# Three weights and the first context rows turned inside the last tile of self attention

## The chip, the cores and the metric

One core of one Trainium2 chip runs the whole kernel. The metric is the device time of one execution in microseconds (us), the median of a few runs. The profile shows one execution by engine: TensorE (PE, with its weight loads as PEld), VectorE (DVE), ScalarE (ACT), GpSimd (POOL), and SyncE (SP), whose queue issues the DMAs of these stages.

## The reference, cut to what matters

```python
x = x + attn(layernorm(x), k, v)                 # self attention: 4096 tokens, 2048 keys, width 512
x = x + xattn(layernorm(x), ctx, ctx, Wq, Wk, Wv, Wo)   # cross attention, 16 heads, 1601 context rows, 4 batches
x = x + ffn(layernorm(x))                        # shared expert and 8 routed experts

def attn(q, k, v):            # q (4096 x 512) in 4 batches, k and v 2048 x 512
    scale = q[:, ::s // 4].reshape(b, -1)        # 4 rows of q give a factor for each of 2048 keys
    return softmax((q @ k.T) * scale) @ v
# xattn begins with k = ctx @ Wk.T + bk, v = ctx @ Wv.T + bv, q = Q @ Wq.T + bq
```

## The kernel before, in words

Matrices that TensorE multiplies at full accuracy are kept as a rounded "high" part and a "low" rest; `matmul3` (L44 to L46) makes one product of three matmuls. An operand that has to be turned goes the same way everywhere: four 128x128 transposes on PE into one PSUM bank, a copy on ACT that rounds (the high part), a subtraction on DVE (the low part).

**Self attention** (`self_attention`). First 16 tiles of K are turned and split (`turn_k`, `high_k`, `low_k`) in three PSUM banks `k_ps`, and 16 tiles of V are split without being turned (`high_v` on ACT; `low_v` on DVE for even tiles, POOL for odd ones, L230). K and V come in 32 loads of 256 KB through seven buffers `raw`; load m waits until the tile that lay in its buffer is done with (`load_raw`, L181). Then follow 32 tiles of 128 tokens. For tile t, PE makes the scores of tile t+1 against four banks of 512 keys (`score`), turns the probabilities of tile t in four groups (`turn_p`, L269), and multiplies them with V in four groups of 12 matmuls (`weigh`); DVE scales the scores (`scale_block`), takes the maximum (`row_max`, L399), makes the low parts and adds the result to x (`add`, L416); ACT makes the exponentials (`exp`, L326) and the high parts. The order on each engine is written out by hand. While K is being prepared, PE alternates: four K tiles, the scores of tile 0 against them, the next four. `high_n(1)` and `low_n(1)` split the normalized tile 1, without which `score(1, 0)` can't begin; `low_n(1)` stands on DVE behind `row_max(0)` and four `low_v`. `exp(0)` waits until all of V is split.

**Between the stages** (`context_keys_values`, `split_weights`). After a barrier, `split_weights` loads Wk, Wv and Wq (1 MB each, L607), turns them in 12 groups (L617) and splits them (L624, L630). After another barrier, a new block loads the biases bk and bv (L711, L713) and the context rows of the first two blocks of 384 keys, turns the first three groups of 128 rows (`turn`, L771; `high_c`, L821; `low_c`, L854), and then begins its loop over 4 batches of 4 blocks: `keys` (12 matmuls for each of four groups of heads, between which the following block's rows are turned) and `values`. DVE waits for both biases before it does anything in this block.

**Later stages** read what this block stored: `project_queries` with the split Wq (kept in the buffer `queries_1`), then the long `cross_attention`, `hidden_layers` and `experts`.

```python
                for i in range(KB):
                    turn_k(i)
                turn(0)
                for j in range(NB):
                    for i in range(KB * (j + 1), KB * (j + 2)) if j + 1 < NB else ():
                        turn_k(i)
                    pe.wait_ge(k_low, KB * (j + 1))
                    score(0, j)
```

## Time and profile before

| | us |
|---|---|
| median of 3 runs | 3995.33 (3993.66 to 4005.34) |
| the profiled execution, own time | 3998.95 |
| its span in the profile | 3997.1 |
| PE busy | 3799.2 |
| DVE busy | 2415.5 |
| POOL busy | 1486.7 |
| ACT busy | 1426.6 |

A timeline row gives the start of a group of like instructions, how long it took, engine, line, operation, the tile written and those read, and in brackets how long the engine sat idle before it and what released it. Engines run beside one another, so a group's time counts for the kernel only where the last engine to finish waits for it.

### The profile page before, as it was taken

What the parts mean: (1) busy time and instruction counts of PE and PEld (TensorE: products, weight loads), DVE (VectorE), ACT (ScalarE), POOL (GpSimd) and SP (SyncE); (2) the same over time, 40 slices, a digit from 0 to 9 for tenths busy, and PEclk for the clock granted to TensorE, in tenths of its full rate; (3) what the DMA queues carried; (4) which work ended last, traced back from release to release, by engine and by line L of the source; (5) the groups of instructions that cost most, each with busy time, mean ns of one, the idle gap of its engine ahead of it and who ended that gap; (6) DMA issues with size and microseconds to landing.
All of it is one profiled execution on the core that took longest, in us unless ns stands there. A gap on an engine that the chain in (4) does not pass through costs nothing. (4 is left out here: it accounts for less than half of the span.)

```text
span 3997.1 us, 63507 instructions
## 1 busy us (share of the span) xinstructions
PE 3799.2 (95%) x19001; PEld 2549.0 (64%) x19161; DVE 2415.5 (60%) x6240; ACT 1426.6 (36%) x1769; POOL 1486.7 (37%) x836
## 2 busy tenths in 40 slices
PE   8999999979987899999999999999999999987997
PEld 6888888868875554444454444444444778766885
DVE  6544444434447688888888888888887433324234
ACT  3122221123222345555554555545555212113332
POOL 1000000000012576666677666677764122220033
PEclk9999999989999999999999999999999999998999
DMA  4000000155554422221122222222202333327587
GB/s 153 32 31 31 31 31 31 34 178 182 189 156 162 113 53 56 55 49 32 41 49 55 56 55 56 55 53 55 55 20 82 122 135 118 106 88 273 165 305 272
DMA packets 224581, 381.59 MB, mean 95 GB/s; under 512 B 17449, under 2 KB 101961, under 8 KB 224333
## 3 DMA queue, kind: packets, MB, share of 16 engines
q1 hardware_dynamic: 197100, 309.73, 26.8%
q0 software_dynamic: 13120, 43.00, 2.9%
q10 hardware_dynamic: 14112, 25.70, 1.7%
q8 instruction: 137, 2.24, 0.2%
q14 instruction: 112, 0.91, 0.1%
HBM read 229.71 MB, written 148.66 MB: 95 GB/s over the span
## 5 line engine op out<-in xcount | busy, mean ns | idle before, releaser
L988 DVE CUSTOM_DVE_ANT_0 xf_unread<-xa_mx_ps,mask_q 128x402 bf16<-128x402 f32 x1984 | 1034.6, 574 | 293.3 <-PE xa_mx_ps L981 167.2
L1575 ACT ACTIVATE probs<-xa_scores 128x1024 f32<-128x1024 f32 (+1 forms) x416 | 417.5, 1024 | 417.6 <-PE xa_scores L1449 381.0
L1575 ACT ACTIVATE xa_probs<-xa_scores 128x1024 f32<-128x1024 f32 (+1 forms) x416 | 417.2, 1024 | 397.8 <-PE xa_scores L1449 358.9
L1410 POOL TENSOR_TENSOR xa_sums<-xa_sums,xa_probs 128x1024 f32<-128x1024 f32 x220 | 519.7, 2382 | 18.1 <-POOL xa_sums L1410 14.8
L1410 POOL TENSOR_TENSOR xa_sums<-xa_sums,probs 128x1024 f32<-128x1024 f32 x220 | 519.5, 2382 | 18.1 <-POOL xa_sums L1410 14.6
L1449 PE MATMUL xa_scores<-mask_t,ident_b 128*128 128x512 bf16 (+1 forms) x1505 | 500.1, 387 | 5.2 <-issue 0.2
L981 PE MATMUL xa_mx_ps<-xa_kp,queries 96*128 96x402 f32 x1024 | 364.5, 418 | 0.8
L981 PE MATMUL xa_mx_ps<-xf_kp,xf_qp 96*128 96x402 f32 x960 | 342.9, 419 | 4.1 <-DVE xf_maxima L988 3.7
L1443 PE MATMUL xa_scores<-xf_qp,xf_kp 97*128 97x512 f32 (+1 forms) x832 | 282.9, 421 | 21.4 <-ACTq L1597 13.3
L981 PEld LDWEIGHTS xa_mx_ps<-xa_kp,queries 96*128 96x128 f32 x1024 | 181.8, 189 | 169.5 <-DVE xf_maxima L988 107.8
L1443 PE MATMUL xa_scores<-queries,xa_kp 97*128 97x512 f32 (+1 forms) x832 | 285.5, 424 | 1.8 <-ACT probs L1575 1.8
L1449 PEld LDWEIGHTS xa_scores<-mask_t,ident_b 128*128 128x128 bf16 (+1 forms) x1664 | 122.8, 100 | 244.3 <-issue 211.6
L981 PEld LDWEIGHTS xa_mx_ps<-xf_kp,xf_qp 96*128 96x128 f32 x960 | 170.6, 189 | 164.7 <-DVE xf_maxima L988 105.7
L219 POOL TENSOR_TENSOR sa_rstd<-sa_var,sa_power 128x1 f32<-128x1 f32 x32 | 17.7, 552 | 663.6 <-DVE sa_var L378 663.6
L333 ACT ACTIVATE sa_pT_high<-sa_pT_ps 128x512 fp32r<-128x512 f32 x128 | 73.1, 597 | 524.2 <-PE sa_pT_ps L269 524.2
L44 PE MATMUL sa_o_ps<-sa_v_high,sa_pT_high 128*128 128x512 f32 x512 | 208.8, 408 | 2.7 <-DVE sa_pT_low L403 2.6
L44 PE MATMUL sa_scores<-sa_kT_high,sa_nT_high 128*128 128x512 f32 x512 | 204.6, 400 | 5.4 <-DVE sa_nT_low L386 5.4
L1443 PEld LDWEIGHTS xa_scores<-xf_qp,xf_kp 97*128 97x128 f32 (+1 forms) x832 | 148.8, 186 | 88.1 <-ACT xa_probs L1575 26.0
L46 PE MATMUL sa_scores<-sa_kT_high,sa_nT_low 128*128 128x512 f32 x512 | 201.2, 393 | 0.0
L46 PE MATMUL sa_o_ps<-sa_v_high,sa_pT_low 128*128 128x512 f32 x512 | 200.9, 392 | 0.0
L45 PE MATMUL sa_scores<-sa_kT_low,sa_nT_high 128*128 128x512 f32 x512 | 200.5, 392 | 0.0
L45 PE MATMUL sa_o_ps<-sa_v_low,sa_pT_high 128*128 128x512 f32 x512 | 199.8, 390 | 0.0
(355 smaller groups left out, 7385.8 us busy)
## 6 DMA issues: line engine op xcount, KB each, us to landing
ex_src<-sorted_in SPq DMA_DIRECT2D x78, 256.0 KB, 2.7
sorted_out<-ex_made ACTq DMA_DIRECT2D x78, 256.0 KB, 2.5
xf_kp<-kT_high SPq DMA_DIRECT2D x16, 800.5 KB
xa_kp<-kT_high SPq DMA_DIRECT2D x16, 800.5 KB
cxl_rows<-in_ctx SPq DMA_DIRECT2D x16, 768.0 KB, 5.4
values<-cxl_v SPq DMA_DIRECT2D x48, 256.0 KB
kT_high<-cxl_kT_high SPq DMA_DIRECT2D x12, 768.0 KB, 4.1
kT_low<-cxl_kT_low SPq DMA_DIRECT2D x12, 768.0 KB, 5.9
```

The costliest lines, as they stand in the source:

```text
L44: pe.matmul(out, lh, rh, start=start, stop=False)
L45: pe.matmul(out, lh, rl, start=False, stop=False)
L46: return pe.matmul(out, ll, rh, start=False, stop=stop)
L219: pool.tensor_tensor(rstd[:, :], var[:, :], power[:, :], ALU.pow).then_inc(root, 1)
L333: act.activation(pT[0][:, j * KB:(j + 1) * KB, :], pT_ps[j % 2][:, :, :], ACT.Copy).then_inc(pT_high, 1)
L981: return pe.matmul(out[:, 0:MKEYS], qp[0:MAXROW, j, first:first + P], kp[0:MAXROW, j, MFIRST[kb]:MFIRST[kb] + MKEYS], start=True, stop=True)
L988: return dve.tensor_tensor_reduce(out=unread[slot % 2][:, :], in0=scores[:, 0:MKEYS], in1=mask_q[:, half * QB + qt, MFIRST[kb]:MFIRST[kb] ...
L1410: pool.tensor_tensor(sums[pr][:, :, :], left[pr][:, :, :], right[pr][:, :, :], ALU.add).then_inc(pool_added, 1)
L1443: pe.matmul(scores[pr][0:keys, jj, :], kp[par][0:ROWS97, j, kt * P:kt * P + keys], qp[par][0:ROWS97, j, queries], start=True, stop=False)
L1449: last = pe.matmul(scores[pr][0:keys, jj, :], ident_b[0:keys, 0:keys], mask_t[0:keys, kt, queries], start=False, stop=True)
L1575: act.activation(prob[ring][pr][0:keys, :, :], scores[pr][0:keys, :, :], ACT.Exp, scale=SCALE).then_inc(exped, 1)
```

## The change: what it does

1. A new object `Opening` holds memory that outlives self attention: `queries` (32 KB a partition) and, until the context block ends, `weights` and `rows`. The turned K (`kT`) of self attention lies in `weights` and `queries`, the buffers `scaled` and `prob` in `rows`.
2. When the scores of the last tile are done, K is no longer needed. In the last tile, PE turns 15 more groups (`turn_last`): 12 of Wk, Wv and Wq, three of the first context block. They use the four banks of `scores`, `high_last` and `low_last` split them into the place of K. The loads of the weights go into `scale`, batches 0 to 2, and are issued after the store of tile 29; two loads of context rows (768 KB each) go into `scaled` and `prob` as these come free, ahead of the last store.
3. `split_weights` is gone, with its barrier, and the context block begins with its loop; its first three groups and both loads of rows are gone from it. Its biases are still loaded at its start.
4. At the start of self attention, PE turns K tiles 0 to 11 in one run, then makes `score(0, 0)`, then turns tiles 12 to 15. On DVE `low_n(1)` moves ahead of `row_max(0)`, behind `scale_block(0, 3)` and six `low_v`; on ACT `high_n(1)` moves from behind V tile 6 to behind V tile 13.
5. The buffers of the first unit's queries and of `queries_1` lie in `queries`; `nT` of `hidden_layers` uses the latter.

```diff
+    def turn_last(n):
+        if n == 0:
+            pe.wait_ge(scaled_to, NB * tiles + NB + 1)
+        if n < GROUPS_W and n % DC == 0:
+            pe.wait_ge(weights_in[n // DC], 16)
+        if n == GROUPS_W:
+            pe.wait_ge(rows_in, 16)
+        if n >= NB:
+            pe.wait_ge(last_low, n - NB + 1)
+        for dc in range(DC):
+            last = pe.transpose(last_ps[n % NB][:, dc, :], last_source(n)[:, dc * P:(dc + 1) * P], ident[:, :])
+        last.then_inc(last_turned, 1)
...
     # PE, one tile
     for j in range(NB):
         weigh(t, j)
         if j + 2 < NB:
             turn_p(t, j + 2)
+        for n in range(FULL) if ahead == 0 else ():
+            turn_last(FULL * j + n)
+    for n in range(FULL * NB, LAST_GROUPS) if ahead == 0 else ():
+        turn_last(n)
...
     # DVE, the end of the last tile: low_last 0 to 2 behind low_p(2), 3 to 5 behind low_p(3)
+    for n in range(2 * FULL, NB * FULL - FULL) if ahead == 0 else ():
+        low_last(n)
     add(t)
+    for n in range(NB * FULL - FULL, LAST_GROUPS) if ahead == 0 else ():
+        low_last(n)
...
     # SP
+    sp.wait_ge(scaled_to, NB * (tiles - S // P) + NB + 1)
+    for w, weight in enumerate(weights):
+        sp.dma_start(scale[:, w, :, :], weight.rearrange("(r p) n -> p r n", p=P)).then_inc(weights_in[w], 16)
     for t in (tiles - 2, tiles - 1):
         load_add(t)
+        if t == tiles - 1:
+            sp.wait_ge(exped, tiles + 2)
+            sp.dma_start(opening.rows[:, 0, 0:FULL, :], ...).then_inc(rows_in, 16)
+            sp.wait_ge(p_turned, NB * tiles + NB + 1)
+            sp.dma_start(opening.rows[:, 1, 0:FULL, :], ...).then_inc(next_rows_in, 16)
         store(t)
+    sp.wait_ge(next_rows_in, 16)
...
     # PE, start of self attention
-    for i in range(KB):
+    for i in range(3 * KB):
         turn_k(i)
-    turn(0)
+        if i == KB - 1:
+            turn(0)
     for j in range(NB):
-        for i in range(KB * (j + 1), KB * (j + 2)) if j + 1 < NB else ():
-            turn_k(i)
         pe.wait_ge(k_low, KB * (j + 1))
         score(0, j)
+        for i in range(3 * KB, 4 * KB) if j == 0 else ():
+            turn_k(i)
...
     # ACT
     for i in range(T1C):
         high_v(i)
-        if i == 6:
+        if i == T1C - 3:
             high_n(1)
...
     # DVE, start of self attention, from here on
     for j in range(NB):
         scale_group(0, j)
-    for i in range(KB, 2 * KB):
+    for i in range(KB, 3 * KB):
         low_k(i)
     for j in range(NB):
         scale_normal(0, j)
     scale_block(0, 0)
-    for i in range(2 * KB, 3 * KB):
+    for i in range(3 * KB, 4 * KB):
         low_k(i)
     normalize(1)
     scale_block(0, 1)
-    for i in range(3 * KB, 4 * KB):
-        low_k(i)
+    for i in (0, 2, 4):
+        low_v(i)
     scale_block(0, 2)
-    for i in (0, 2):
+    for i in (6, 8, 10):
         low_v(i)
     scale_block(0, 3)
+    low_n(1)
     row_max(0)
-    for i in (4, 6):
-        low_v(i)
-    low_n(1)
-    for i in range(8, T1C, 2):
+    for i in (12, 14):
         low_v(i)
...
     # the context block, SP (PE, ACT and DVE lose their three first groups likewise)
     sp.dma_start(k_bias[:, :], bk.rearrange("(c p) -> p c", p=P), ...).then_inc(bias_in, 16)
     sp.dma_start(v_bias[:, :], bv.partition_broadcast(P)).then_inc(bias_in, 16)
-    load(0, 0)
-    load(0, 1)
     for s in range(2):
         sp.dma_start(q_rows[s][:, :, :], x_rows[s]).then_inc(q_rows_in[s], 16)
...
     # the context block, DVE: PE's first instruction of the loop waits for cT_low
     dve.wait_ge(bias_in, 32)
-    dve.sem_inc(cT_low, 3)
+    dve.sem_inc(cT_low, 3 + TILES[0])
```

## Rows read from the trace of the kernel before

**Rows 1.** The page, part 1: busy time, share, instructions.

```profile
PE 3799.2 (95%) x19001; PEld 2549.0 (64%) x19161; DVE 2415.5 (60%) x6240; ACT 1426.6 (36%) x1769; POOL 1486.7 (37%) x836
```

**Rows 2.** Windows: PE, PEld, DVE, ACT, POOL busy, then PEclk, DMA share, GB/s.

```profile
810.00:815.00 5.00, 0.00 (x0) 0.00 (x0) 0.00 (x0) 0.00 (x0) 0.00 (x0) 0.63 0.57 146
815.00:820.00 5.00, 2.54 (x12) 2.54 (x13) 0.69 (x1) 1.13 (x2) 0.00 (x0) 0.50 1.05 397
...
840.00:845.00 5.00, 5.00 (x19) 4.90 (x19) 0.69 (x1) 0.81 (x2) 0.00 (x0) 0.50 1.00 385
```

**Rows 3.** Timeline of PE from the last tile to the first keys.

```profile
802.37 0.60 PE L269 MATMUL sa_pT_ps<-ident,sa_prob 128*128 128x128 f32 x4
802.72 0.48 PE L44 MATMUL sa_o_ps<-sa_v_high,sa_pT_high 128*128 128x512 f32 x1
...
808.07 0.39 PE L46 MATMUL sa_o_ps<-sa_v_high,sa_pT_low 128*128 128x512 f32 x1
817.46 7.41 PE L617 MATMUL cxw_banks<-ident,cxw_rows 128*128 128x128 f32 x48 [9.00 <-DMA cxw_rows<-in_L_xattn_Wk_w]
...
839.83 1.08 PE L771 MATMUL cxl_banks<-ident,cxl_rows 128*128 128x128 f32 x4 [1.67 <-DVE cxl_cT_low L854]
840.56 0.67 PE L44 MATMUL cxl_outs<-cxl_cT_high,cx_wk_high 128*128 128x384 f32 x1
```

**Rows 4.** Timeline of SP's queue, the same stretch and tiles 29 to 31.

```profile
771.66 0.36 SPq L172 DMA_DIRECT2D x<-sa_out  x1
...
795.53 0.43 SPq L168 DMA_DIRECT2D sa_x_add<-in_x  x1
...
827.63 0.37 SPq L711 DMA_DIRECT2D cxl_k_bias<-in_L_xattn_Wk_b  x1
828.04 0.51 SPq L713 DMA_DIRECT2D cxl_v_bias<-in_L_xattn_Wv_b  x1
```

**Rows 5.** Timelines of ACT and DVE in the last tile and the weights.

```profile
803.00 0.60 ACT L333 ACTIVATE sa_pT_high<-sa_pT_ps 128x512 fp32r<-128x512 f32 x1 [2.60 <-PE sa_pT_ps L269]
...
803.63 0.69 DVE L403 TENSOR_TENSOR sa_pT_low<-sa_pT_ps,sa_pT_high 128x512 fp32r<-128x512 f32 x1 [2.51 <-ACT sa_pT_high L333]
...
824.88 2.47 DVE L630 TENSOR_TENSOR queries<-cxw_banks,queries 128x512 fp32r<-128x512 f32 x4
```

**Rows 6.** DMA issues, 790 to 870: count, KB each, us from issue to landing.

```profile
probs<-x SPq DMA_DIRECT2D x2, 1024.0 KB, 10.8
...
cxw_rows<-in_L_xattn_Wq_w SPq DMA_DIRECT2D x1, 1024.0 KB, 10.0
...
cxl_v_bias<-in_L_xattn_Wv_b SPq DMA_DIRECT2D x1, 256.0 KB, 4.0
```

**Rows 7.** Timeline of PE in the first 60 us.

```profile
16.59 1.09 PE L252 MATMUL sa_pT_ps<-ident,sa_prob 128*128 128x128 f32 x4 [0.30 <-DVE sa_kT_low L421]
...
34.85 0.60 PE L244 MATMUL sa_nT_ps<-ident,sa_normed 128*128 128x128 f32 x4
...
40.85 0.79 PE L44 MATMUL sa_scores<-sa_kT_high,sa_nT_high 128*128 128x512 f32 x1 [5.40 <-DVE sa_nT_low L386]
...
51.86 1.03 PE L269 MATMUL sa_pT_ps<-ident,sa_prob 128*128 128x128 f32 x8
...
57.25 0.47 PE L44 MATMUL sa_o_ps<-sa_v_high,sa_pT_high 128*128 128x512 f32 x1 [1.15 <-DVE sa_pT_low L403]
```

**Rows 8.** Timelines of ACT, DVE and DMA issues in the first 60 us.

```profile
32.67 1.22 ACT L351 ACTIVATE sa_v_high<-sa_prob 128x512 fp32r<-128x512 f32 x2
...
34.31 1.77 DVE L426 TENSOR_TENSOR sa_v_low<-sa_out,sa_v_high 128x512 fp32r<-128x512 f32 x1
...
36.71 2.29 DVE L399 TENSOR_REDUCE sa_neg_max<-sa_scaled 128x1 f32<-128x2048 f32 x1
...
48.16 2.01 ACT L326 ACTIVATE sa_prob<-sa_scaled,sa_neg_max 128x2048 f32<-128x2048 f32 x1 [1.78 <-POOL sa_v_low L230]
...
sa_prob<-in_L_attn_v SPq DMA_DIRECT2D x10, 256.0 KB, 3.2
```

More of the change, by code:

```diff
@@ L105, in self_attention @@
         sb, ps, sem = allocator(ctx, nc, "sa")
-        kT = [sb(f"kT_{part}", [P, DC, T1], F32R) for part in ("high", "low")]
+        kT = opening.keys
         vs = [sb(f"v_{part}", [P, T1C, D], F32R) for part in ("high", "low")]
@@ L122, in self_attention @@
         scores = ps("scores", [P, NB, BANK])
+        last_ps = [scores[:, n, :].rearrange("p (c n) -> p c n", n=P) for n in range(NB)]
         nT_ps = ps("nT_ps", [P, DC, P])
@@ L526, with __init__ @@
 assert TILES_B == KT
+WIDE = max(KEYS) + 1
+class Opening:
+    def __init__(self, nc, late, early):
+        self.queries = late.enter_context(nc.sbuf_tensor("queries", [P, 2, GH, S], F32R, side="right"))
+        weights = early.enter_context(nc.sbuf_tensor("weights", [P, 4, DC, D], F32R, side="right"))
+        self.rows = early.enter_context(nc.sbuf_tensor("rows", [P, 2, 4, D], F32, side="right"))
+        self.keys = [weights[:, :, :, :].rearrange("p w c n -> p (w c n)").rearrange("p (c n) -> p c n", n=T1),
+                     self.queries[:, :, :, :].rearrange("p h j n -> p (h j n)").rearrange("p (c n) -> p c n", n=T1)]
+        self.first, self.second = self.queries[:, 0, :, :], self.queries[:, 1, :, :]
+        halves = self.second.rearrange("p j n -> p (j n)").rearrange("p (h c n) -> p h c n", h=2, n=D)
+        self.wq = [halves[:, part, :, :] for part in range(2)]
+        self.wk, self.wv = [[weights[:, 2 * w + part, :, :] for part in range(2)] for w in range(2)]
+        self.weights = [self.wk, self.wv, self.wq]
+        flat = self.first.rearrange("p j n -> p (j n)")
+        size = DC * WIDE
+        self.cT = [flat[:, part * size:(part + 1) * size].rearrange("p (c n) -> p c n", n=WIDE) for part in range(2)]
 class MaskPreparation:
@@ new lines, in store @@
+                def store(b, q):
+                    s = BLOCKS * b + q
+                    places = [one(out, b)[:, span(q)].rearrange("(c p) n -> p c n", p=P) for out in kT_out]
+                    parts = list(group_parts(b, q))
+                    sp.wait_ge(k_low, 4 * (s + 1))
+                    sp.sem_inc(carried, 1)
+                    for part, dst in enumerate(places):
+                        sp.dma_start(dst, words(kT[part][:, :, 0:KEYS[q]])).then_inc(k_stored, 16)
+                    sp.wait_ge(v_done, before(b, q) + TILES[q] + 1 + TILES_B)
+                    for dst, src in parts:
+                        sp.dma_start(dst, src).then_inc(v_stored, 16)
@@ L616, in _, with keys @@
                     for dc in range(DC):
[L617 removed]
+                        last = pe.transpose(banks[:, r % 2, dc * n:(dc + 1) * n],
+                                            rows[0:n, q % 2, r, dc * P:(dc + 1) * P], ident[0:n, 0:n])
                     last.then_inc(turned, 1)
+                def keys(b, q, following):
+                    s = BLOCKS * b + q
+                    for hd in range(DC):
+                        if following and hd < TILES[following[1]]:
+                            turn(*following, hd)
+                        pe.wait_ge(v_done, before(b, q) - max(TILES[q - 1] - 1 - hd, 0) + 1 + TILES_B)
+                        for dc in range(DC):
+                            last = matmul3(pe, outs[:, hd, 0:even(q)], [w[:, dc, hd * P:(hd + 1) * P] for w in wk],
+                                           [c[:, dc, 0:even(q)] for c in cT[q % 2]], dc == 0, dc == DC - 1)
+                        last.then_inc(k_made, 1)
@@ new lines, in values @@
+                def values(b, q):
+                    s = BLOCKS * b + q
+                    for r in range(TILES[q]):
+                        n, first = size(q, r), r * P
+                        pe.wait_ge(k_low, 4 * s + r + 1)
+                        for dc in range(DC):
+                            last = matmul3(pe, outs[0:n, r, :], [c[:, dc, first:first + n] for c in cT[q % 2]],
+                                           [w[:, dc, :] for w in wv], dc == 0, dc == DC - 1)
+                        last.then_inc(v_made, 1)
@@ L620, in _, with high_c @@
+                loops(pe, body)
             @block.scalar
             def _(act):
-                for n, (w, r) in enumerate(cases):
-                    act.wait_ge(turned, n + 1)
-                    act.activation(outs[w][0][:, :, r * P:(r + 1) * P], banks[:, n % BANKS, :, :], ACT.Copy).then_inc(high_done, 1)
+                def high_c(b, q, r):
+                    act.wait_ge(v_made, before(b, q - 1) + 1 + TILES_B)
+                    n, first = size(q, r), r * P
+                    act.wait_ge(turned, before(b, q) + r + 2 + TILES_B)
+                    act.activation(
```

468 lines of the change are left out of this document (211 added, 257 removed).

## The prediction

> **What bounds the kernel now.** I read the busy times first: TensorE is busy 3799.2 us of the 3997.1, the next engine 2415.5 [rows 1]. So the end is set by PE's work and by the places where PE stands still, about 200 us in all, and work added to another engine is free while PE has work of its own. Then I looked for the standstills around the change, in the timeline and the windows.
>
> At the handoff from self attention to the context block PE does nothing useful for long: its last product starts at 808.07 and the first key product at 840.56, and between them lie a wait of 9.00 us for the weights, 7.41 us of transposes, and the wait for context rows and their split [rows 3]. The bracket behind 817.46 names the load as what ended that idle time. The granted clock falls to 0.5, the lower level of 1.2 GHz, in this stretch, and is still 0.50 while the first keys are made from 840 to 845 [rows 2].
>
> At the start, before the first `weigh` at 57.25, PE waits mainly once: 5.40 us until 40.85 for the low part of normalized tile 1. That wait began when `turn(1)`, started at 34.85, was through [rows 7]. DVE makes that low part late, behind a row maximum of 2.29 us and V splits of which two, beside POOL, took 1.77 instead of about 0.7 [rows 8].
>
> **The handoff, step by step.** Zero is the end of PE's last product: 808.07 + 0.23 = 808.3 (products follow one another at 0.23).
>
> Loads. The weights are now issued behind the store at 771.66 [rows 4]. The third took 10.0 us when all three were issued together [rows 6], so they land by about 783; they are first turned after 799. The load of x for tile 30 stands behind these 3 MB in SP's queue and lands about 784; it is needed at 794. The context rows are issued behind 795.53 [rows 4]; if they took even as long as a 1 MB load in company, 10.8 us [rows 6], they would land at 807, ahead of their use. The second context load waits for the last turned probabilities, and the last store stands behind it; both are on their way by the time `add` is done. All this costs nothing; if the weights were late, each us would be one of PE.
>
> Added work on PE. Groups 0 to 8 stand ahead of the last product group. Four transposes push the next product back by 802.72 - 802.37 = 0.35 [rows 3]; nine groups cost 3.2, and one more change from transposes to products about 0.1. The last product now ends at 811.6 (812.3 if a group costs 0.43).
>
> The tail. Groups 9 to 14 have nothing to hide them. For one group the rows give 0.63 from PE's start to ACT's (802.37 to 803.00), 0.63 to DVE's (803.63) and 0.69 for DVE [rows 3, 5], 1.95 in all; DVE does one each 0.6 in a run (four in 2.47) [rows 5]. The `add` of about 0.75 on DVE lies inside the first group's 1.95. Group 9 is through at 1.95, 10 to 12 by 3.8, and 13, which waits for the bank of group 9, by 4.4, 14 by 5.0. So self attention ends at 811.6 + 5.0 = 816.6. Its last store, issued near 812.8, ends before that.
>
> The barrier. DVE ended at 824.88 + 2.47 = 827.35 and SP issued at 827.63 [rows 4, 5]: 0.3, so the new block begins at 816.9.
>
> What is late next: the biases. PE's first instruction of the loop waits for a semaphore that DVE raises only after both biases. The bias bv is issued 0.41 after the block's start and lands 4.0 later [rows 4, 6]: 821.3. With 0.2 for the two semaphores PE starts the loop at 821.5. Before, its first instruction in the loop (`turn` of the next block) was at 839.83 [rows 3]. The handoff gives 839.83 - 821.5 = 18.3 us. The padding on POOL takes 0.3 and hides under this wait.
>
> The Trainium skill, page "DMA: Bandwidth & Descriptors", section "Anatomy of one DMA — SWDGE (gpsimd) path", fits a DMA as 2.0 us fixed plus its bytes at 436 GB/s. Its estimate for the 256 KB of this bias is 2.6 us where the row shows 4.0 [rows 6]. By it the handoff would give 1.4 more, 19.7. I keep the row, since it is this very load.
>
> The clock. PE stands still from about 815 to 821.5. An idle time of 5.40 us was followed by products at half rate [rows 7], and so were the first keys before [rows 2]. So both kernels begin the loop at 1.2 GHz and I count no difference; if the clock stayed up, the 5 us at half rate would give back about 2.5.
>
> Inside the block: the two 1 MB loads of x rows and the mask are issued right behind the biases. The mask is wanted by DVE only after the first 20 us of products. Nothing.
>
> **The start.** Turns of K 8 to 11 now follow the one at 16.59 [rows 7], 0.85 each at the low clock, to 20.4. Then `score(0, 0)` to 23.2, turns of 12 to 15 with one wait for a bank to 25.6, and three scores of 2.75 each to 33.9. Before, `turn(1)` was at 34.85 [rows 7], so PE gains 0.95 by then. That alone is worth nothing, since PE goes on waiting for the low part of tile 1, whose chain is this. ACT ends K at 26.4 and V tile 0 is split on DVE at 31.5, behind `normalize(1)` and `scale_block(0, 1)`, which frees the buffer of V tile 7. Tiles 7 to 13 are issued from 31.6 to 34.0; the first lands 3.2 later [rows 8], the others each 0.65 on (256 KB at the 397 GB/s that these engines moved [rows 2]), the last at 38.1. ACT needs 0.6 for it [rows 8] and 0.6 for `high_n(1)`, to 39.4; `low_n(1)` is done at 40.1. DVE is free for it: its even V tiles to 10, two of them slowed to about 1.3 by POOL, and `scale_block(0, 3)` end at 38.8. Products start 0.7 earlier than at 40.85.
>
> Then `turn_p(0, 0)` stands at 51.15 for 51.86 [rows 7]. `exp(0)`, at 48.16 before [rows 8], needs V tile 15 and the row maximum; DVE ends these at 43.6, so it starts near 43.7. DVE then has `normalize(2)` and the first scale blocks done while PE still makes scores, where before it did them from 50.4 on and the first low part came too late: the 1.15 ahead of 57.25 [rows 7] goes. `weigh(0, 0)` stands at 55.2 instead of 57.25. The start gives 2.0 us. Bounds: each us by which V tile 13 is late is one us of PE. A loss of 1, if ACT gets it at 41; a gain of 3.7, if the V splits don't slow one another.
>
> **Loop and later stages.** The tile loop's instructions are the same in other places of memory; so are the queries and `nT` later. I count zero. A price for this has no row. Below nothing there is no reason either way; above, one per cent of the 23.4 us between the stores at 771.66 and about 795.1 [rows 4] would be 0.23 a tile, 7 us in all.
>
> **The sum.** 18.3 + 2.0 = 20.3. The profiled execution took 3998.95 and the median is 3.6 lower, at 3995.33; counted from the median the forecast is 3975 us.
>
> **The rivals.** (a) The handoff gives less: 0.15. Either the bias waits for the 2 MB issued behind it (with them, all 2.25 MB at 397 GB/s take 5.7 and the load about 7.7, so 3.7 later), or the six tail groups run one behind another (6 x 1.95 = 11.7 for 5.0, so 6.7 later). For the first speaks that nothing of that size was issued so close behind it before; against it, that it is first in the queue. Against the second speak four free banks. Time 3979 to 3982. (b) The clock stays at 2.4 GHz through the handoff: 0.05, 3972. An idle time of some 6 us speaks against it. (c) At the start the moved `high_n(1)` waits for V and PE loses 1 instead of gaining 2: 0.12, 3978. For it speaks that seven V loads now stand before it; against it, that V begins earlier. (d) No change that can be told, the whole under 12 us: 0.07. It takes both delays of (a), or memory that slows the loop by a per cent, and time 3984 to 3990. (e) Slower: 0.03. The mechanism is the tile loop with its operands in other memory: it decides from (20.3 + 12) / 31 = 1.04 us a tile, 4.5 per cent, then 4007 and more. PE's rows alone leave no such room unless the products themselves slow down, and only addresses change.
>
> **How the numbers follow.** The forecast, a gain of 18 to 22 us, has 0.58. Faster by over 0.3 per cent (12 us, about what a measurement of this kernel can tell from no change) is the forecast with (a), (b) and (c): 0.90; the same 0.07; slower 0.03. The range reaches down to (b) together with the start's upper bound (3972 - 1.7) and some 2 us of the spread between runs, 3968, and up to the larger delay of (a) together with (c), 6.7 + 3 above the forecast, 3985.
>
> **What the changed profile would show.** The transposes of the weights on PE between products of the last tile, 0.35 a group; the last DVE group some 5 us behind the last product; the context loop's first instruction at 819.5 (821.5, less the 2.0 won at the start), some 10 us behind the last product, with the load of bv as what is waited for; PEclk 0.5 there. At the start: PE's wait for `sa_nT_low` still about 5.5 us, ending near 40.1; the exponential at 43.7; no wait ahead of the first `weigh`, at 55.2. The prediction is wrong if weights or rows are waited for in the last tile, if V tile 13 is late, or if the tile loop takes other than its 23.4 us.

## The result and the profile after

The changed kernel takes 3988.88 us (median of 16 runs, 3984.75 to 3991.73), beside it the kernel before 3997.14: ratio 0.9978, interval 0.997 to 0.9986. It gained 8.3 us by the medians, 0.2 per cent, where 20 was forecast. The interval leaves out 1, but the gain is under the 0.3 per cent that the prediction took for the least that a measurement of this kernel can tell from no change. The profiled execution took 3987.95 with a span of 3986.1, 11.0 under the span of before. The loss lies in the step "Loop and later stages … I count zero".

The page's busy line, as in [rows 1]:

```profile
PE 3810.8 (96%) x19160; PEld 2544.4 (64%) x19161; DVE 2416.2 (61%) x6240; ACT 1425.4 (36%) x1769; POOL 1485.2 (37%) x836
```

TensorE is busy 11.6 us longer with the same work. That is a hint that something besides the waits changed, and no more: the trace of before holds 19001 matmul records beside 19161 weight loads, that of the changed kernel 19160, so part of the difference may be records that are missing.

**The handoff** came nearly as forecast. PE in the last tile and up to the first keys, the answer to [rows 3]:

```profile
805.83 1.47 PE L323 MATMUL sa_scores<-ident,sa_scale 128*128 128x128 f32 x12
807.06 0.48 PE L44 MATMUL sa_o_ps<-sa_v_high,sa_pT_high 128*128 128x512 f32 x1
...
818.26 0.39 PE L46 MATMUL sa_o_ps<-sa_v_high,sa_pT_low 128*128 128x512 f32 x1
818.49 1.47 PE L323 MATMUL sa_scores<-ident,sa_scale 128*128 128x128 f32 x12
819.80 1.96 PE L323 MATMUL sa_scores<-ident,rows 128*128 128x128 f32 x12
828.74 1.09 PE L810 MATMUL cxl_banks<-ident,rows 128*128 128x128 f32 x4 [6.99 <-DVEq L912]
829.48 0.67 PE L44 MATMUL cxl_outs<-queries,weights 128*128 128x384 f32 x1
```

Three groups of transposes take 807.06 - 805.83 = 1.23, 0.41 each. From the end of the last product (818.49) to the loop's first instruction (828.74) are 10.25 us, where before it was 839.83 - 808.3 = 31.5. With 3.7 for the nine groups ahead, the handoff gives 17.6 us. SP's queue, as in [rows 4]:

```profile
777.61 0.36 SPq L190 DMA_DIRECT2D x<-sa_out  x1
778.18 0.39 SPq L224 DMA_DIRECT2D sa_scale<-in_L_xattn_Wk_w  x1
...
802.25 0.45 SPq L229 DMA_DIRECT2D rows<-in_ctx  x1
...
823.72 0.37 SPq L750 DMA_DIRECT2D cxl_k_bias<-in_L_xattn_Wk_b  x1
824.51 0.34 SPq L752 DMA_DIRECT2D cxl_v_bias<-in_L_xattn_Wv_b  x1
```

DVE's last group, and the landing of the bias (as in [rows 5, 6]):

```profile
819.75 3.68 DVE L506 TENSOR_TENSOR queries<-sa_scores,queries 128x512 fp32r<-128x512 f32 x6 [0.32 <-ACT queries L384]
```

```profile
cxl_v_bias<-in_L_xattn_Wv_b SPq DMA_DIRECT2D x1, 256.0 KB, 3.9
```

DVE ends at 823.43, 4.94 behind the last product (forecast 5.0). The block begins 0.29 later (0.3), the bias is issued 0.79 behind its start (0.41) and lands 3.9 later (4.0). The clock fell as forecast; windows as in [rows 2]:

```profile
820.00:825.00 5.00, 1.65 (x12) 0.99 (x10) 3.43 (x6) 2.39 (x5) 0.31 (x3) 0.91 0.16 53
825.00:830.00 5.00, 1.26 (x6) 1.29 (x7) 0.00 (x0) 0.13 (x1) 0.00 (x0) 0.50 0.73 219
830.00:835.00 5.00, 5.00 (x20) 4.90 (x19) 1.31 (x2) 1.50 (x3) 0.00 (x0) 0.56 1.05 397
```

The key products that follow ran at half rate (0.32 us from one start to the next, later 0.17) for 5.05 us in the changed kernel and for 5.02 in the kernel before, so the clock makes no difference in this pair.

**The start** gave half of its 2.0 us. PE, as in [rows 7]:

```profile
33.47 0.60 PE L273 MATMUL sa_nT_ps<-ident,sa_normed 128*128 128x128 f32 x4
41.64 0.79 PE L44 MATMUL sa_scores<-weights,sa_nT_high 128*128 128x512 f32 x1 [7.57 <-DVE sa_nT_low L441]
...
56.11 0.47 PE L44 MATMUL sa_o_ps<-sa_v_high,sa_pT_high 128*128 128x512 f32 x1
```

ACT and DVE in the same stretch, as in [rows 8]:

```profile
34.28 1.29 ACT L406 ACTIVATE sa_v_high<-rows 128x512 fp32r<-128x512 f32 x2 [3.84 <-DMA rows<-in_L_attn_v]
37.10 0.63 ACT L406 ACTIVATE sa_v_high<-sa_out 128x512 fp32r<-128x512 f32 x1 [1.53 <-DMA sa_out<-in_L_attn_v]
...
40.28 0.58 ACT L368 ACTIVATE sa_nT_high<-sa_nT_ps 128x512 fp32r<-128x512 f32 x1
```

```profile
40.89 0.69 DVE L441 TENSOR_TENSOR sa_nT_low<-sa_nT_ps,sa_nT_high 128x512 fp32r<-128x512 f32 x1 [0.67 <-ACT sa_nT_high L368]
```

PE is ready earlier (33.47 for 34.85) and waits longer, 7.57 for 5.40. The low part ends at 41.58 where 40.1 was forecast: ACT stood idle 3.84 and 1.53 for V tiles, and the moved `high_n(1)` is behind all of them. The second of these waits is for V tile 9, and it begins on DVE. Tile 9 takes the buffer `out` of tile 2, whose low part DVE made until 33.24, so it was issued at 33.27 and landed 3.8 later:

```profile
31.46 1.78 DVE L481 TENSOR_TENSOR sa_v_low<-sa_out,sa_v_high 128x512 fp32r<-128x512 f32 x1
```

```profile
33.27 0.33 SPq L199 DMA_DIRECT2D sa_out<-in_L_attn_v  x1
```

From there ACT took about 0.65 for each of the tiles 9 to 13. That is part of rival (c). The first `weigh` still starts 1.14 earlier. The wait of 1.15 ahead of it is gone as forecast, but E4 below shows that most of the 1.14 is the clock of this execution.

**The tile loop** is where the rest went. Products of self attention by their operands between 100 and 700 us (count, then busy us and mean ns of one), of the kernel before:

```profile
L44 PE MATMUL sa_o_ps<-sa_v_high,sa_pT_high 128*128 128x512 f32 x400 | 163.3, 408 | 0.3 <-DVE sa_pT_low L403 0.3
L46 PE MATMUL sa_o_ps<-sa_v_high,sa_pT_low 128*128 128x512 f32 x400 | 156.9, 392 | 0.0
L45 PE MATMUL sa_o_ps<-sa_v_low,sa_pT_high 128*128 128x512 f32 x400 | 156.1, 390 | 0.0
L44 PE MATMUL sa_scores<-sa_kT_high,sa_nT_high 128*128 128x512 f32 x394 | 155.9, 396 | 0.0
L46 PE MATMUL sa_scores<-sa_kT_high,sa_nT_low 128*128 128x512 f32 x395 | 154.3, 391 | 0.0
L45 PE MATMUL sa_scores<-sa_kT_low,sa_nT_high 128*128 128x512 f32 x394 | 153.2, 389 | 0.0
```

The same of the changed kernel, where K lies in `weights` and `queries`:

```profile
L44 PE MATMUL sa_o_ps<-sa_v_high,sa_pT_high 128*128 128x512 f32 x396 | 161.6, 408 | 0.1
L44 PE MATMUL sa_scores<-weights,sa_nT_high 128*128 128x512 f32 x390 | 155.5, 399 | 0.0
L46 PE MATMUL sa_scores<-weights,sa_nT_low 128*128 128x512 f32 x391 | 155.1, 397 | 0.0
L46 PE MATMUL sa_o_ps<-sa_v_high,sa_pT_low 128*128 128x512 f32 x395 | 154.8, 392 | 0.0
L45 PE MATMUL sa_scores<-queries,sa_nT_high 128*128 128x512 f32 x390 | 154.4, 396 | 0.0
L45 PE MATMUL sa_o_ps<-sa_v_low,sa_pT_high 128*128 128x512 f32 x395 | 153.7, 389 | 0.0
```

Read the means: the products with V are the same (the three sum to 1190 and 1189), those with K went from 1176 to 1192. There are 16 such threes in a tile's scores, so 16 x 16 ns = 0.26 us a tile. The stores, one a tile, say the same. Two of them 24 tiles apart, of the kernel before and then of the changed one:

```profile
168.16 0.36 SPq L172 DMA_DIRECT2D x<-sa_out  x1
...
747.52 0.35 SPq L172 DMA_DIRECT2D x<-sa_out  x1
```

```profile
167.94 0.35 SPq L190 DMA_DIRECT2D x<-sa_out  x1
...
753.22 0.35 SPq L190 DMA_DIRECT2D x<-sa_out  x1
```

That is 579.36 / 24 = 24.140 us a tile and 585.28 / 24 = 24.387; 0.247 x 31 = 7.6 us. The sum 17.6 + 1.1 - 7.6 = 11.1 is what the loop's first instruction gained (839.83 - 828.74) and meets the 11.0 between the spans. All tile intervals below are made in this way.

How far such an interval can be trusted, the runs show themselves. Five executions with the places of E1 gave 24.166 or 24.167 (E1, E6, E7, E12, E13). Three with the places of the kernel before gave 24.140, 24.140 (E4) and 24.100 (E8). So a difference of 0.04 a tile says nothing, and one of 0.2 is clear. A total time given below without a ratio is that of a single execution, and such times scatter by as much as the loop's loss.

### The profile page after: what moved, and what is told of

Its sections match the earlier page's. It is cut to its first block and busy times, and to the rows that moved or that the text cites. A ratio compares the mean times of both kernels' runs of the same rounds, so it can differ in the third digit from the quotient of the medians.

```text
span 3986.1 us, 63658 instructions
## 1 busy us (share of the span) xinstructions
PE 3810.8 (96%) x19160; PEld 2544.4 (64%) x19161; DVE 2416.2 (61%) x6240; ACT 1425.4 (36%) x1769; POOL 1485.2 (37%) x836
## 5 line engine op out<-in xcount | busy, mean ns | idle before, releaser
L1482 PE MATMUL xa_scores<-mask_t,ident_b 128*128 128x512 bf16 (+1 forms) x1664 | 548.8, 387 | 0.0
L1443 POOL TENSOR_TENSOR xa_sums<-xa_sums,probs 128x1024 f32<-128x1024 f32 x220 | 519.2, 2380 | 18.1 <-POOL xa_sums L1443 14.3
L1013 PE MATMUL xa_mx_ps<-xf_kp,queries 96*128 96x402 f32 x960 | 342.8, 418 | 5.0 <-DVE xf_maxima L1020 3.6
L1476 PE MATMUL xa_scores<-queries,xf_kp 97*128 97x512 f32 (+1 forms) x832 | 283.3, 422 | 21.2 <-ACTq L1630 13.3
L1013 PEld LDWEIGHTS xa_mx_ps<-xf_kp,queries 96*128 96x128 f32 x960 | 170.8, 189 | 164.9 <-DVE xf_maxima L1020 108.2
L248 POOL TENSOR_TENSOR sa_rstd<-sa_var,sa_power 128x1 f32<-128x1 f32 x32 | 17.6, 550 | 674.2 <-DVE sa_var L433 674.2
L44 PE MATMUL sa_scores<-weights,sa_nT_high 128*128 128x512 f32 x512 | 205.2, 401 | 7.6 <-DVE sa_nT_low L441 7.6
L1476 PEld LDWEIGHTS xa_scores<-queries,xf_kp 97*128 97x128 f32 (+1 forms) x832 | 148.7, 186 | 88.0 <-ACT xa_probs L1608 26.0
L46 PE MATMUL sa_scores<-weights,sa_nT_low 128*128 128x512 f32 x512 | 203.8, 398 | 0.0
L45 PE MATMUL sa_scores<-queries,sa_nT_high 128*128 128x512 f32 x512 | 203.4, 397 | 0.0
```

The costliest lines, as they stand in the source:

```text
L44: pe.matmul(out, lh, rh, start=start, stop=False)
L45: pe.matmul(out, lh, rl, start=False, stop=False)
L46: return pe.matmul(out, ll, rh, start=False, stop=stop)
L248: pool.tensor_tensor(rstd[:, :], var[:, :], power[:, :], ALU.pow).then_inc(root, 1)
L1013: return pe.matmul(out[:, 0:MKEYS], qp[0:MAXROW, j, first:first + P], kp[0:MAXROW, j, MFIRST[kb]:MFIRST[kb] + MKEYS], start=True, stop=True)
L1443: pool.tensor_tensor(sums[pr][:, :, :], left[pr][:, :, :], right[pr][:, :, :], ALU.add).then_inc(pool_added, 1)
```

## The experiments

The places meant below are bytes within a partition, as the built program puts its tensors. K and V are the operands that stream through TensorE; the turned queries `nT` and the turned probabilities `pT` are loaded as its weights. In the kernel before, all of these start at multiples of 64 and K and `nT`, V and `pT` lie whole multiples of 512 apart. In the changed kernel the top of memory, from which `queries` and `weights` are laid out, is 32 off a multiple of 64, and K came to lie so. My first theory was this start. It seemed to explain the first runs, and it is wrong.

**E1, the start of K mended in the changed kernel.** `queries`, `weights` and `rows` lie 32 bytes lower (and, by a second pad, three tensors of the later stages 64 lower, which the loop doesn't touch):

```diff
+        late.enter_context(nc.sbuf_tensor("pad", [P, 8], F32, side="right"))
         self.queries = late.enter_context(nc.sbuf_tensor("queries", ...
```

> The changed kernel with 32 bytes of padding, so that the turned K, the split weights and the queries begin at a multiple of 64 bytes in every partition (after the change they begin 32 bytes beyond one; before it K began at one). Nothing else moves. Theory A (a 512-column operand that is streamed from an address 32 bytes off costs TensorE some 5 ns a matmul): a tile of self attention takes 24.14 us again instead of 24.39, self attention gives back 7 to 8 us, later stages 0 to 6 more: 8 to 14 us less than the changed kernel, 17 to 21 less than the one before. Theory B (the place high in the memory, or its neighbours, costs it): a tile stays at 24.39. Theory C (the handoff and the start gave less than forecast, and the loop's 0.25 us is of the new instruction order): a tile stays at 24.39.

The interval is 24.166, the time 3982.56 (ratio 0.9969, 0.9957 to 0.9981), the span 3980.9. The loop's loss is gone but for 0.026 a tile, with no instruction changed: where these tensors lie is what cost the 7.6 us. The time came out 6.3 under the changed kernel's, less than the 8 to 14 expected, so nothing speaks for a gain in the later stages.

**E2, E3, E5: K moved in the kernel before,** both parts by 32 bytes, the low alone, the high alone. This is E2's edit; in E3 the first pad stands ahead of the low part and the second behind it, in E5 they stand ahead of the high part and behind it.

```diff
+        sb("pad0", [P, 8])
         kT = [sb(f"kT_{part}", [P, DC, T1], F32R) for part in ("high", "low")]
+        sb("pad1", [P, 8])
```

> The kernel before with both turned K parts moved by 32 bytes, and the tensors behind them by 64. No instruction differs. Theory A: a tile takes 24.39 us instead of 24.14, the products with V are unchanged, the kernel is 7 to 8 us slower than before. Theory B: no change, since K stays at the low end of the memory. Theory C: no change.

> The kernel before with only the low part of K moved by 32 bytes. Theory A: only the 16 matmuls of a tile that stream it (one in three of the scores) are slower, so a tile takes 24.14 + 0.08 = 24.22 us. Theory B and C: 24.14. If what counts is that the two parts lie alike to one another, 24.39.

> The kernel before with only the high part of K moved by 32 bytes; the low part and V stay where they were modulo 64. Moving the low part alone cost 0.227 us a tile of the 0.273 that moving both cost, not the third that a price per matmul gives. Theory A1 (a change from an operand on a multiple of 64 to one off it costs, both ways, and one off it costs little by itself): about 24.36 us a tile again. Theory A2 (only the low part's place matters, because of its place beside what the other engines write): 24.14 to 24.19. Theory A (a price per matmul): 24.14 + 0.18 = 24.32.

Both parts: 24.413 a tile and 4002.59 us (1.0021, 1.0011 to 1.0031), so the loss appears in the kernel before with nothing else of the change. The low alone 24.367 (3996.55), the high alone 24.380 (3996.47): one part costs nearly what both do, which no price per matmul gives. And what I took for harmless: the second pad moved all that stands behind K by 64.

**E9, everything of self attention 64 bytes further,** one pad ahead of K.

> The kernel before with 64 bytes of padding ahead of K, so that every tensor of self attention lies 64 bytes on, K too, and still at a multiple of 64. In the three runs that shifted K by 32 bytes, all tensors behind it lay 64 on, so this is their control. Theory A2 (an operand of the scores that begins 32 bytes off a multiple of 64 costs some 0.23 us a tile, one part of K as well as both): 24.14 us a tile, as before. Rival D (the 64 bytes of the others did it, say of the turned tokens that are loaded as weights): 24.36 to 24.41.

24.127 (3999.11 us). I read it as a control that clears the 64 bytes behind K. It clears only a common shift.

**E11, V moved by 32,** and what stands behind it by 128.

> The kernel before with only V, both parts, 32 bytes on (the tensors behind it by 128). The products with V have the same form as the scores: 48 matmuls of 512 columns a tile. If the price is one of a streamed operand's place in general, a tile takes 24.36 to 24.41 us; if it is peculiar to the scores, 24.14.

24.580 and 4007.55 us: V costs as well, so it seemed. But the products with K rose too (1176 to 1191), though K had not moved. That row was the first against the theory.

**E14, K and V in place, the rest 128 further; E15, the same with V's low part 32 off.**

```diff
         vs = [sb(f"v_{part}", [P, T1C, D], F32R) for part in ("high", "low")]
+        sb("pad1", [P, 32])
```

> The kernel before, K and V where they are, and everything behind V 128 bytes further along: a control for the run in which V stood 32 bytes off and the rest 128. By the theory that only the operands that stream through TensorE count, the tile interval is 24.13 to 24.15. If what stood behind V made part of the 0.44, it is over 24.25.

> The kernel before with only the low part of V 32 bytes off a multiple of 64, the rest 128 further along. If each matmul pays for its own streamed operand, the low part, streamed once where the high part is streamed twice, costs a third of the 0.44 of both: 24.29. If one part off costs nearly what both cost, as with K (0.23 and 0.24 for one part, 0.27 for both), the interval is 24.5 to 24.6 and the per-matmul theory falls for V as it did for K.

E14 has every start at a multiple of 64 and takes 24.500 (3999.55 us). With that the theory of the start falls. E15, where V's low part also starts off, takes 24.387 (4001.66), less than E14.

**E16, K 16 bytes off.**

> The kernel before with both parts of K 16 bytes off a multiple of 32, and V and the rest 64 further along. If what costs is a start that is no multiple of 64 bytes, the tile interval is 24.38 to 24.42 as with 32 bytes. If it is something of the 32 alone, it is 24.14; if a start off 32 as well costs more, it is over 24.5.

24.413 (3996.60 us), the same as with 32: no price by the unit. Here too all that stands behind K had moved by 64.

**E17 and E18, the two accounts against each other.** Either everything 32 further, so that each start is off and the places to one another are kept; or K and V in place and only what is behind them 64 further.

```diff
+        sb("pad0", [P, 8])       # E17, ahead of kT
         kT = ...
         vs = ...
+        sb("pad1", [P, 16])      # E18 instead, behind vs
```

> The kernel before with every tensor of self attention 32 bytes further along: K, V and the turned queries and probabilities all start 32 bytes off a multiple of 64, and stand to one another as before. Theory of the start (an operand that doesn't start at a multiple of 64 bytes is dear): the tile interval is 24.5 or more, since K and V are off. Theory of the relative place (what counts is where the streamed operand, K or V, stands to the operand loaded as weights, the turned queries or probabilities): 24.13 to 24.15, as with everything 64 further along.

> The kernel before, K and V where they are, and everything behind V 64 bytes further along: the control for the runs with K 32 bytes off, in all of which the rest had moved by 64. Theory of the start: 24.14. Theory of the relative place: 24.3 to 24.5, since with 128 bytes it was 24.50 though every start stayed at a multiple of 64; then the 32 bytes of K were not what cost in the earlier runs.

E17, everything off 64:

```profile
L46 PE MATMUL sa_o_ps<-sa_v_high,sa_pT_low 128*128 128x512 f32 x400 | 156.7, 392 | 0.0
L44 PE MATMUL sa_scores<-sa_kT_high,sa_nT_high 128*128 128x512 f32 x395 | 156.3, 396 | 0.0
...
L46 PE MATMUL sa_scores<-sa_kT_high,sa_nT_low 128*128 128x512 f32 x395 | 154.3, 391 | 0.0
```

E18, K and V untouched:

```profile
L44 PE MATMUL sa_o_ps<-sa_v_high,sa_pT_high 128*128 128x512 f32 x385 | 158.3, 411 | 0.0
L44 PE MATMUL sa_scores<-sa_kT_high,sa_nT_high 128*128 128x512 f32 x395 | 157.8, 399 | 0.0
L46 PE MATMUL sa_scores<-sa_kT_high,sa_nT_low 128*128 128x512 f32 x396 | 156.4, 395 | 0.0
L45 PE MATMUL sa_scores<-sa_kT_low,sa_nT_high 128*128 128x512 f32 x395 | 155.7, 394 | 0.0
L45 PE MATMUL sa_o_ps<-sa_v_low,sa_pT_high 128*128 128x512 f32 x385 | 152.0, 395 | 0.0
L46 PE MATMUL sa_o_ps<-sa_v_high,sa_pT_low 128*128 128x512 f32 x384 | 151.3, 394 | 0.0
```

24.113 with every start off (3990.20 us), 24.593 with none off (4006.66); the kernel before, executed once beside them, took 3986.75. So a start off 64 costs nothing by itself, and what counts is how the tensors behind V lie to K and V. The products that got slower take K or V as streamed operand and `nT` or `pT` as weights, so I describe a kernel by the distance between these two. All of it together, with the weights' place less the streamed operand's in bytes over a multiple of 512, and the sum of the three mean ns:

| kernel | `nT` less K high, low | `pT` less V high, low | us a tile | K's three | V's three |
|---|---|---|---|---|---|
| before | 0, 0 | 0, 0 | 24.140 | 1176 | 1190 |
| E9, all +64 | 0, 0 | 0, 0 | 24.127 | 1175 | 1191 |
| E17, all +32 | 0, 0 | 0, 0 | 24.113 | 1176 | 1190 |
| changed | -96, -96 | 0, 0 | 24.387 | 1192 | 1189 |
| E1 | -64, -64 | 0, 0 | 24.166 | 1182 | 1187 |
| E2 | 32, 32 | 0, 0 | 24.413 | 1192 | 1191 |
| E3 | 64, 32 | 0, 0 | 24.367 | 1189 | 1189 |
| E5 | 32, 0 | 0, 0 | 24.380 | 1190 | 1191 |
| E16 | 48, 16 | 0, 0 | 24.413 | 1192 | 1191 |
| E18 | 64, 64 | 64, 64 | 24.593 | 1188 | 1200 |
| E14 | 128, 128 | 128, 128 | 24.500 | 1189 | 1201 |
| E11 | 128, 128 | 96, 96 | 24.580 | 1191 | 1203 |
| E15 | 128, 128 | 128, 96 | 24.387 | 1189 | 1191 |

Each column of sums follows its own pair of operands. Every kernel with both differences at 0 takes 24.10 (E8, below) to 24.14. With K's pair off it takes 0.23 to 0.27 more, E1 excepted, and with V's off as well another 0.11 to 0.23 (E14 less E15, E18 less E3). Two rows fit no simple rule: -64 in E1 is nearly free where 64 costs, and in E15 V's pair costs nothing though both of its differences occur among the dear ones. In E18 the sums account for 0.35 of the 0.45 a tile only. What E3 and E5 seemed to show of one part is now plain: in both the high part's pair was off.

One thing these pads don't separate: no run moves `nT` or `pT` alone. `scaled`, `prob` and the other tensors behind V moved with them. For `scaled` and `prob` the changed kernel and E10 help. In the changed kernel these two lie a multiple of 512 from K and 96 off V, and K's products were slow and V's were not; in E10 they lie 32 off K at no cost. For the rest it is argued, and so is whether it matters that PE loads `nT` and `pT` or that ACT and DVE write them.

**E10, only the rows buffer off 32,** on top of E1, since `scaled` and `prob` moved in the change as well; **E8, the large tensors of all stages at multiples of 64** in the kernel before, in case the later stages hide more of this.

> The aligned changed kernel (24.17 us a tile) with only the buffer of the scaled scores and the exponentials put back to 32 bytes beyond a multiple of 64, where the changed kernel has it; K stays aligned. Theory A2: 24.17. Rival R (what slows the tile in the changed kernel is this buffer, which DVE and ACT write while PE reads K): 24.39.

> The kernel before with a gap of 32 bytes ahead of every tensor of 4 KB a partition or more that would not begin at a multiple of 64. Self attention is as it was (its K and V are at one). Moved are among others the mask, the second queries and keys and the probabilities of cross attention, the split weights and one part of the context rows, and the operands of the query projection. Theory A: the later stages' matmuls of 512 columns gain 5 ns each where their streamed operand was off: up to 1664 with the mask and 832 with the second queries, 12 us, and about 4 in the two smaller stages: 5 to 16 us less than before. If a price exists only where two kinds of operand alternate, 0 to 8.

E10: 24.193 (3978.59 us), 0.03 from E1 and so no effect that can be told. E8: 24.100 and 3996.32 us, 1.0006 (0.9997 to 1.0014), no gain where 5 to 16 us were expected. It keeps the start, not the relative place, and so says nothing of the latter in the later stages.

**E4, the new order of the start alone,** in the kernel before.

> The kernel before with the new order of the start of self attention alone. By the forecast's walk 2.0 us less; by what the changed kernel's trace shows (first product with V at 56.11 for 57.25) 1.1 less, with PE's wait for the low part of tile 1 at about 7 us. A rival: the order is worth nothing by itself and the 1.1 us is the clock, which rose earlier in that one execution: 0 to -1.

3993.86, ratio 0.9998 (0.9989 to 1.0007):

```profile
42.17 0.80 PE L44 MATMUL sa_scores<-sa_kT_high,sa_nT_high 128*128 128x512 f32 x1 [7.51 <-DVE sa_nT_low L387]
```

The first `weigh` begins at 57.08 for 57.25: in these two executions the order of the start is worth 0.2 us. The 0.97 to the changed kernel's 56.11 is the clock, as the rival said, and not K's landing, which was later there (first turn at 6.20 for 5.71). The same turn of K in E4 and in the changed kernel:

```profile
16.20 1.09 PE L252 MATMUL sa_pT_ps<-ident,sa_prob 128*128 128x128 f32 x4 [0.56 <-DVE sa_kT_low L422]
```

```profile
16.47 0.63 PE L281 MATMUL sa_pT_ps<-ident,rows 128*128 128x128 f32 x4 [1.84 <-DVE queries L476]
```

From this turn to the last one of K are 9.19 us in E4 and 8.11 in the changed kernel; the granted clock from 45 to 50 was 0.73 and 0.91. The kernel before made its turn at 16.59 in 1.09 as well [rows 7], so it compares with E4 and not with the changed kernel.

**E13, the handoff alone,** with E1's pad and the old start.

> The changed kernel with the old order of the start, and with queries, weights and rows 32 bytes further along so that they begin at a multiple of 64 bytes: the handoff by itself. If the handoff is worth the 17.6 us that the marks of the two profiled executions give and the start little, as the start order alone measured (0.2 per cent at most), the tile interval is 24.14 to 24.17 and the time some 16 to 18 us under the kernel before, 3977 to 3980 against 3995. If part of it is given back later, by a clock that now falls elsewhere or by a slower context stage, the time is 3982 to 3986 with the same marks at the handoff.

3979.67 (ratio 0.9967, 0.9957 to 0.9978), interval 24.167, the loop's first instruction 10.6 us behind the last product. 14.3 us less than before by the medians, where 16 to 18 were expected and the marks of the profile give 17 (31.5 - 10.6 - 3.7); nothing says that part of it is given back at a definite place. Cross attention alone, from its first score to its last, took from 1714.8 to 1722.0 us in these kernels without its code being touched, so sums of single profiles are good to some 3 us.

**E6, the release of the loop ahead of the bias wait,** on E1. PE waits for a counter that DVE raises behind both biases without needing them.

```diff
-                dve.wait_ge(bias_in, 32)
                 dve.sem_inc(cT_low, 3 + TILES[0])
+                dve.wait_ge(bias_in, 32)
```

> The aligned changed kernel, with DVE raising the semaphore for PE's first context instruction before it waits for the two biases. No work differs. If the load of the bias is what PE waits for at the handoff (5.0 us from the block's start to PE's first instruction, of which 0.3 is the padding on POOL), PE begins the loop about 4.6 us sooner, 3.4 us after its last transpose instead of 8, and the kernel takes about 4.6 us less than the aligned one; if the clock also stays at 2.4 GHz over the shorter gap, up to 2.5 more. If something else is late next (the high part of the first keys on ACT needs the bias too), 0 to 2.

3981.12 (0.9973, 0.9963 to 0.9983). PE starts the loop 5.4 us behind the start of its last transposes where E1 took 9.0, but then waits 1.76 more at its first product: other starting counters still stood behind the loads in SP's queue and behind the wait on DVE. From last store to first product 8.6 for 10.1, 1.6 of the 4.6 expected. Of that the times show nothing: 12.5 us under the kernel before beside it, E1 12.3.

**E7, tile 1 split earlier at the start,** on E1: `high_n(1)` back behind V tile 6, and `low_n(1)` on DVE ahead of V tiles 8 and 10.

```diff
-                    if i == T1C - 3:
+                    if i == 6:
...
-                for i in (6, 8, 10):
-                    low_v(i)
+                low_v(6)
                 scale_block(0, 3)
                 low_n(1)
+                for i in (8, 10):
+                    low_v(i)
```

> The aligned changed kernel with the split of normalized tile 1 ahead: on ACT behind V tile 6 again, on DVE behind V tile 6 and the last scaled bank, with V tiles 8 and 10 and the row maximum after it. If PE's wait for that low part (7.57 us in the changed kernel) is set by the seven V loads that the change put before it, the wait falls to 1 to 2 us and the scores of tile 1 start near 35.5 instead of 40.7. The exponential then sets the end of the start, near 47: 3 to 5 us less than the aligned kernel. If V and the exponential are later by as much, nothing.

```profile
37.84 0.51 PE L44 MATMUL sa_scores<-weights,sa_nT_high 128*128 128x512 f32 x1 [2.43 <-DVE sa_nT_low L441]
```

From `turn(1)` to the first `weigh` 19.99 us for E1's 23.25: 3.3 less. But `turn(1)` itself came 2.4 later in this execution, so the first `weigh` is only 0.9 earlier (54.80 for 55.69). The median, 3980.78 (0.9968, 0.9955 to 0.9981), is 1.8 under E1's, within the spread. The rule in it: `low_n(1)` was held by `high_n(1)`, and that by V's loads.

**E12, all mends together:** E1's pad, E7's order, and every starting counter raised ahead of the bias loads on SP and the bias wait on DVE.

```diff
+                for st in rows_in:
+                    sp.sem_inc(st, 16)
+                sp.sem_inc(k_stored, 48)
+                sp.sem_inc(v_stored, 32)
                 sp.dma_start(k_bias[:, :], ...
```

> The aligned changed kernel with the split of tile 1 ahead (as in the run of that name) and with all the starting increments of the context block, on DVE and SP, ahead of the loads of the biases and of the wait for them. In the earlier run with one increment moved, PE waited 3.41 us for SP's increment behind the two bias loads and 1.76 us for DVE's second one behind the wait. If those are what is left, the first key product follows the last store of self attention by about 6 us instead of 8.5, and the kernel takes 3 to 4 us less at the handoff and 2 to 3 less at the start than the aligned one: 3975 to 3979 where the kernel before takes 3995. If ACT, which still needs the biases, holds PE back at the fifth group of keys, 1 to 2 us less is won.

3973.50 us (3971.07 to 3975.79), ratio 0.9943 (0.993 to 0.9957), span 3971.7: faster than both kernels, and a little more than expected.

```profile
812.49 1.96 PE L323 MATMUL sa_scores<-ident,rows 128*128 128x128 f32 x12
817.82 1.09 PE L812 MATMUL cxl_banks<-ident,rows 128*128 128x128 f32 x4 [3.37 <-SPq L753]
818.56 0.67 PE L44 MATMUL cxl_outs<-queries,weights 128*128 128x384 f32 x1
```

The first key product follows the last store, at 812.16, by 6.4 us (E1: 10.1), and stands at 818.56 for E1's 822.65. That is 4.1 of the 9.2 us between the two spans (3971.7 and 3980.9); most of the rest lies behind cross attention, where no edit reaches, and isn't explained. What is left at the handoff is the tail of turned groups and the barrier. By the table, 96 bytes ahead of V instead of E1's pad would bring both differences to 0 in the changed kernel. E1's 24.166 leaves no more than 0.03 to 0.07 a tile to win by that, and this wasn't tried.

## Why the prediction was wrong, step by step

- **Loads of weights and rows cost nothing:** right; PE waits for neither in the last tile.
- **Nine groups 0.35 each:** 0.41, 3.7 for 3.3.
- **Tail 5.0, barrier 0.3:** right (4.94, 0.29).
- **Bias issued 0.41 after the block's start, landing 4.0:** mis-sized by 0.4 in the issue, right in the landing. The Trainium skill, page "DMA: Bandwidth & Descriptors", section "Anatomy of one DMA — SWDGE (gpsimd) path", has a fit that gives an estimate of 2.6 us. It is a fit of DMAs that go through GpSimd, and this one goes through SP's queue; the row says 3.9, and the choice of the row held. In all the handoff gave 17.6 for 18.3. Rival (a) did not come: first in the queue, the bias kept its time with 2 MB issued 0.66 us behind it.
- **The clock:** right; 0.50 and 0.56 in the windows over the first keys, at half rate for 5.05 us as before for 5.02. Rival (b) did not come.
- **The start gives 2.0:** mis-sized. V's loads did not follow one another at 0.65 from 34.8 on: tile 9 was held until 33.27 by DVE's slow split of tile 2 and landed 3.8 later, so the low part was late by 1.5 and the wait grew. 1.1 in the profile, 0.2 alone in an execution with the clock of before (E4).
- **"Loop and later stages … I count zero":** the step that failed. It took an unchanged instruction in another place for an unchanged duration. It measured +0.247 a tile, 7.6 us, and of 20.3 forecast 11.1 stayed in the profiled pair, 8.3 in the medians. Rival (d) named this way and nearly this size ("0.23 a tile, 7 us in all") and gave it 0.07, with a time of 3984 to 3990 that holds the 3988.88; I had derived it as an arbitrary one per cent, and left most of its band out of the range, which ended at 3985. That the cause is where the tensors lie is shown from both sides: E1 takes the loss away in the changed kernel by 32 bytes, E2 and E18 bring it into the kernel before. In the kernel before it is the place of what stands behind V relative to K and V, not the start (E17, E18), and the table narrows it to the weight operand. For the changed kernel the finer rule is argued only. E1 changed the start and the distance (-96 to -64) together, and -64 is the one distance of K's that cost next to nothing. A cure by the distance alone wasn't run.

Open are the mechanism (nothing here shows what meets what inside the engine or the memory), why -64 is nearly free where 64 costs, and E15. On the difference between 11.1 at the marks and 8.3 by the medians no run decides; the spread between executions is of that size.

## What to carry to other kernels

A change that moves operands of the innermost product has a term of its own, even if no instruction changes: compare the mean of those products before and after, and price one per cent of the loop as a likely case when it holds most of the time. When a pad is the experiment, list all that the pad moves; five runs here (E2, E3, E5, E9, E11) were read wrongly until one moved only what stands behind. Before a small difference is read, look at what kernels with the same places give: three here spread over 0.04 us a tile. And a wait that ends in a load is shortened by no reordering that leaves the load's consumers in the way: look for what the waiting instruction holds without needing it (E6, E12), and move all of it.

## What the runs showed of the hardware

- A matmul of 128 x 512 with its weights loaded beside it took 3 to 5 ns longer in the mean, of some 230 from one start to the next, in most kernels in which the weight operand stood 16 to 128 bytes off a multiple of 512 from the streamed one, with no wait shown (E1, where K's products took 2 ns more, and V in E15 are the exceptions). The Trainium skill, page "SBUF — State Buffer", section "Who interferes with whom", gives PE two read ports, one for the streamed operand and one for weight loads, as independent. If that is taken to mean that it makes no difference how the two operands lie to each other, the runs differ: E17 and E18 take 24.113 and 24.593 us a tile.
- 32 bytes off 64 for every operand cost nothing in the loop (24.113 in E17 for 24.140).
- Landing of a 256 KB load spread over all partitions from one row of 2 KB: 4.0 us in the kernel before, with 1.5 MB of context rows issued from 1.1 us behind it on, and 3.9 in the changed one, with 2 MB issued from 0.66 behind it on.
- With a standstill of PE of 3.37 us (E12) the granted clock was 0.64 over the window from 815 to 820 and 0.68 to 825, and back at 1.00 from there on; after one of 6.99 us (the changed kernel) it was 0.50 and 0.56 in two windows.
- How long the first key products stayed at half rate differed between executions, from 2.0 us (E17, and E1 with a wait of 7.08 us ahead) to 5.4 (E8, E11). From the first key product to the 48th it took 10.1 to 11.6 us by that, so two single profiles can differ by 1.5 us here with no edit behind it.
